# Decoder layer: the high-part passes of two products put first, and the last output tile cut in a half and two quarters

### What is the reference?

```python
x = x + attn(layernorm(x), Wq, Wk_down, Wv_down, Wk_up, Wv_up, Wo)       # 32 heads, 8 KV heads, causal
x = x + fake_quant(layernorm(x)) @ fake_quant(ctx)                       # ctx: 1024 x 1024 per batch
h = layernorm(x)
q = h @ Wq_w.T; scores = q @ keys.T                                      # router, 64 experts
top_vals, top_idx = top_k(scores, 16); gate = scatter(softmax(top_vals)) # 16 of 64
z = h @ A_w.T                                                            # 512 columns, 8 per expert
x = x + ((z.reshape(.., 64, 8) * gate[..., None]).reshape(.., 512) @ B_w.T) * 2
```

### What does the change do?

Three places. The first down product (pair 0, `hp` 0) waits for the high parts of its two tiles, makes its eight high-high and its eight low-weight passes, waits for the low parts and makes the other eight. The first tile's z, which came after the router product in two parts of 12 passes around the score product, begins as soon as the high parts of h are there, with 16 passes; then the wait for the low parts, the router product, three passes, the score product, and five passes. The last tile's second half of the output is made in two products of 256 columns in two banks, each is added by itself, and the tile is stored in three DMAs (512, 256 and 256 columns) in place of one. No pass is left out or added.

```diff
@@ sync
                 if i >= 2:
                     t = i - 2
-                    sp.wait_ge(out_done, 2 * t + 2)
-                    sp.dma_start(out[t], x_sb[:, t, :]).then_inc(stored, 16)
-            sp.wait_ge(stored, 16 * TT)
+                    if t < TT - 1:
+                        sp.wait_ge(out_done, 2 * t + 2)
+                        sp.dma_start(out[t], x_sb[:, t, :]).then_inc(stored, 16)
+                    else:
+                        for n, (lo, hi) in enumerate(((0, HALF), (HALF, HALF + HALF // 2), (HALF + HALF // 2, DIM))):
+                            sp.wait_ge(out_done, 2 * t + 1 + n)
+                            sp.dma_start(out[t][:, lo:hi], x_sb[:, t, lo:hi]).then_inc(stored, 16)
+            sp.wait_ge(stored, 16 * (TT + 2))
@@ vector
+            def last_quarters():
+                t = TT - 1
+                for n, bank in enumerate((X_BANK[1], H_BANK[0])):
+                    at = slice(HALF + n * HALF // 2, HALF + (n + 1) * HALF // 2)
+                    dve.wait_ge(out_full, 2 * t + 2 + n)
+                    nc.vector.scalar_tensor_tensor(x_sb[:, t, at], ps[:, bank, 0:HALF // 2], gate_scale[:, t:t + 1],
+                                                   x_sb[:, t, at], ALU.mult, ALU.add).then_inc(out_done, 1)
...
-                if 0 <= i - 2 < TT:
+                if i - 2 == TT - 1:
+                    last_quarters()
+                elif i >= 2:
                     out_add(i - 2, 1)
@@ tensor
+            def split_parts(out_, pairs, passes, start, stop):
+                steps = [(i, j, lhs, rhs) for i, j in passes for lhs, rhs in pairs]
+                for n, (i, j, lhs, rhs) in enumerate(steps):
+                    ins = nc.tensor.matmul(out_, lhs(i), rhs(j), start=start and n == 0,
+                                           stop=stop and n == len(steps) - 1)
+                return ins
...
-                    if hp == 0:
+                    if hp == 0 and pair > 0:
                         pe.wait_ge(ht_lo, 4 * (pair + 1))
                     if pair == 0:
                         pe.wait_ge(wo_lo, hp + 1)
...
-                    ins = split_product(ps[:, DOWN_BANK[hp], part * 2 * P:(part + 1) * 2 * P],
-                                        [(lambda i, k=k: wo_sb[:, hp, i, k * P:(k + 1) * P],
-                                          lambda j, k=k: h_block(b, k // 4)[:, j, k % 4, at:at + 2 * P])
-                                         for k in range(KT)])
+                    out_ = ps[:, DOWN_BANK[hp], part * 2 * P:(part + 1) * 2 * P]
+                    pairs = [(lambda i, k=k: wo_sb[:, hp, i, k * P:(k + 1) * P],
+                              lambda j, k=k: h_block(b, k // 4)[:, j, k % 4, at:at + 2 * P]) for k in range(KT)]
+                    if pair == 0 and hp == 0:
+                        pe.wait_ge(ht_hi, 4)
+                        split_parts(out_, pairs, ((0, 0), (1, 0)), True, False)
+                        pe.wait_ge(ht_lo, 4)
+                        ins = split_parts(out_, pairs, ((0, 1),), False, True)
+                    else:
+                        ins = split_product(out_, pairs)
...
+            def last_quarters():
+                t = TT - 1
+                pe.wait_ge(out_done, 2 * t)
+                pe.wait_ge(x_added, 2 * TT)
+                for m_, bank in enumerate((X_BANK[1], H_BANK[0])):
+                    at = slice(m_ * HALF // 2, (m_ + 1) * HALF // 2)
+                    split_product(ps[:, bank, 0:HALF // 2],
+                                  [(lambda n, k=k: z_t[:, t % 2, n, k * P:(k + 1) * P],
+                                    lambda m, k=k: b_parts[m][:, 2 * k + 1, at]) for k in range(BT)]
+                                  ).then_inc(out_full, 1)
...
+            def first_scores():
+                pe.wait_ge(h3_hi, 2)
+                pe.wait_ge(wq_lo, 7 * (CYCLES - 1) + 11 + KT // 2)
+                z0 = ps[:, z_bank(0), :]
+                split_parts(z0, z_pairs(0, range(KT)), ((0, 0), (0, 1)), True, False)
+                pe.wait_ge(h3_lo, 2)
+                pe.wait_ge(router_lo, 1)
+                router(0)
+                split_parts(z0, z_pairs(0, range(3)), ((1, 0),), False, False)
+                score_product(0)
+                split_parts(z0, z_pairs(0, range(3, KT)), ((1, 0),), False, True).then_inc(z_done, 1)
...
             turn_h3()
-            scores(0)
+            first_scores()
             for i in range(2, TT + STEPS_AHEAD):
...
                 out_product(i - 2, 0)
                 if i == TT:
                     turn_z()
-                out_product(i - 2, 1)
+                if i - 2 < TT - 1:
+                    out_product(i - 2, 1)
+            last_quarters()
```

More of the change, by code:

```diff
@@ L2017, in turn_z, with z_pairs, router @@
                 ins.then_inc(z_turned, 1)
-            def z_part(t, tiles):
[L2020 to L2032, removed]
+            def last_quarters():
[8 more added lines that the diff above has]
+                                  ).then_inc(out_full, 1)
+            def z_pairs(t, tiles):
+                return [(lambda n, k=k: h3_t[:, t % 2, n, k * P:(k + 1) * P],
+                         lambda m, k=k: a_sb[:, m, k // 2, (k % 2) * HALF:(k % 2 + 1) * HALF]) for k in tiles]
+            def z_part(t, tiles):
+                return split_product(ps[:, z_bank(t), :], z_pairs(t, tiles), start=tiles[0] == 0, stop=tiles[-1] == KT - 1)
+            def router(t):
                 for n in range(2 * KT):
@@ L2040, in scores, with score_product @@
                 ins.then_inc(r_done, 1)
+            def score_product(t):
+                pe.wait_ge(r_copied, t + 1)
+                nc.tensor.matmul(ps[:, SMALL_BANK, S_COL:S_COL + EXPERTS], r_q[:, t % 2, :], keys_sb[:, :],
+                                 start=True, stop=True).then_inc(s_done, 1)
+            def first_scores():
[9 more added lines that the diff above has]
+                split_parts(z0, z_pairs(0, range(3, KT)), ((1, 0),), False, True).then_inc(z_done, 1)
+            def scores(t):
+                pe.wait_ge(h3_landed[t % 2], h3_dmas(t))
+                pe.wait_ge(s_copied, t)
+                router(t)
                 if t == 1:
@@ L2046, in scores @@
                 z_part(t, range(0, KT // 2))
-                pe.wait_ge(r_copied, t + 1)
-                nc.tensor.matmul(ps[:, SMALL_BANK, S_COL:S_COL + EXPERTS], r_q[:, t % 2, :], keys_sb[:, :],
-                                 start=True, stop=True).then_inc(s_done, 1)
+                score_product(t)
                 z_part(t, range(KT // 2, KT)).then_inc(z_done, 1)
             turn_h3()
-            scores(0)
+            first_scores()
             for i in range(2, TT + STEPS_AHEAD):
```

### What did one profiled run look like?

How to read it: one execution, slowest core, us unless ns; L and a number is a source line. 1 busy time by engine, 2 the same in 40 slices (tenths; PEclk the granted TensorE clock), 3 DMA queues, 4 the chain that set the end, 5 groups by cost and what they waited for, 6 DMA issues and landing times.

```text
span 1100.5 us, 19648 instructions
## 1 busy us (share of the span) xinstructions
PE 1064.6 (97%) x6229; PEld 568.3 (52%) x6236; DVE 905.9 (82%) x1861; ACT 530.8 (48%) x1081; POOL 407.9 (37%) x423
## 2 busy tenths in 40 slices
PE   6999989999999999999999999999999999969998
PEld 5976544555555555555555555555555554434443
DVE  7979588988797878788888888787978799888973
ACT  5665465555444545454545455454445454233420
POOL 2239555544343435344342444353434233000000
PEclk9999999999999999999999999999999999989999
DMA  8026156654454455454544554554445389224442
GB/s 318 11 96 237 52 101 149 147 141 96 126 136 114 99 138 138 107 131 114 136 101 118 133 119 113 132 124 114 107 118 138 81 195 248 90 44 84 104 97 86
DMA packets 229601, 135.74 MB, mean 123 GB/s; under 512 B 200112, under 2 KB 202288, under 8 KB 228656
## 3 DMA queue, kind: packets, MB, share of 16 engines
q1 hardware_dynamic: 229552, 135.11, 48.5%
HBM read 68.23 MB, written 17.83 MB: 78 GB/s over the span
## 4 chain that ended last, share of the span: by engine, by line
PE 86%; DVE 8%; ACT 2%; issue 2%; DMA 1%; POOL 1%; POOLq 0%; DVEq 0%; ACTq 0%; SPq 0%
PE ps L1712 82%; PE ps L1965 2%; ACT prob L1042 1%; DVE prob L1435 1%; DVE wo_sb L1196 1%; DVE h_b L1196 1%; PE ps L2036 1%; PE ps L1726 1%; DMA wq_sb<-wo_in 1%; DVE x_sb L1417 1%; DVE prob_t L1196 1%; DVE o_t L1196 0%; DVE wq_sb L1196 0%; DVE prob_s L1196 0%; DMA prob_t<-prob_s 0%
## 5 line engine op out<-in xcount | busy, mean ns | idle before, releaser
L767 POOL TENSOR_SCALAR prob<-prob,row_inv 128x128 f32<-128x128 f32 (+3 forms) x256 | 198.9, 796 | 442.3 <-DVE row_inv L1406 442.3
L1712 PE MATMUL ps<-wo_sb,o_t 128*128 128x512 f16 x1536 | 351.7, 379 | 1.8 <-DVE x_sb L1417 1.7
L1712 PE MATMUL ps<-h_b,wq_sb 128*128 128x512 f16 x1524 | 346.3, 382 | 0.0
L1042 ACT ACTIVATE prob<-prob,neg_max 128x128 f32<-128x128 f32 (+3 forms) x256 | 140.6, 550 | 223.8 <-DVE neg_max L1441 223.8
L1712 PEld LDWEIGHTS ps<-h_b,wq_sb 128*128 128x128 f16 x1524 | 148.8, 99 | 179.1 <-issue 5.9
L1712 PEld LDWEIGHTS ps<-wo_sb,o_t 128*128 128x128 f16 x1536 | 147.1, 98 | 170.5 <-DVE x_sb L1417 5.8
L1417 DVE SCALAR_TENSOR_TENSOR x_sb<-ps,x_sb 128x512 f32<-128x512 f32 x256 | 174.4, 686 | 51.4 <-PE ps L1712 50.4
L1712 PE MATMUL ps<-prob_t,v_sb 128*128 128x128 f16 (+2 forms) x960 | 115.9, 273 | 7.0 <-DMA prob_t<-prob_s 7.0
L1712 PE MATMUL ps<-k_t,q_t 128*128 128x512 f16 (+3 forms) x768 | 114.8, 299 | 0.2
L1435 DVE CUSTOM_DVE_ANT_0 prob<-ps,mask 128x512 f32<-128x512 f32 (+3 forms) x256 | 110.3, 484 | 2.3 <-issue 1.6
L1712 PEld LDWEIGHTS ps<-prob_t,v_sb 128*128 128x128 f16 x960 | 83.2, 98 | 36.9 <-DMA prob_t<-prob_s 7.9
(11 more groups left out here) (147 smaller groups left out, 1140.8 us busy)
## 6 DMA issues: line engine op xcount, KB each, us to landing
wq_in<-in_wq SPq DMA_DIRECT2D x64, 256.0 KB, 3.5
wo_in<-in_wo SPq DMA_DIRECT2D x32, 512.0 KB, 3.9
side_in<-in_ctx SPq DMA_DIRECT2D x16, 512.0 KB, 4.3
kv_parts<-wo_sb SPq DMA_DIRECT2D x7, 1024.0 KB, 5.4
x_sb<-in_x SPq DMA_DIRECT2D x8, 512.0 KB, 9.4
ctx_quantised<-side_out SPq DMA_DIRECT2D x16, 256.0 KB, 2.9
h_b<-ctx_quantised SPq DMA_DIRECT2D x2, 2048.0 KB, 10.6
out<-x_sb SPq DMA_DIRECT2D x8, 512.0 KB, 2.9
```

The costliest lines, as they stand in the source:

```text
L767: ins = nc.gpsimd.tensor_scalar(at, at, row_inv[:, u % 2, q:q + 1], S_P, ALU.mult, ALU.mult)
L1042: ins = nc.scalar.activation(at, at, ACT.Exp, bias=neg_max[:, n % 2, q:q + 1], scale=SOFTMAX, accum_out=row_sum[:, n % 2, q:q + 1])
L1712: ins = nc.tensor.matmul(out_, lhs(i), rhs(j), start=start and n == 0, stop=stop and n == 3 * len(pairs) - 1)
```

### How fast was the old version?

| what | value |
|---|---|
| time, median of 3 runs | 1102.18 us (1101.66 to 1102.24) |
| the profiled execution's own time | 1102.29 us |
| its span | 1100.5 us |
| mean granted TensorE clock | 0.994 |
| PE (TensorE matmul) busy | 1064.6 us, 97% of the span |
| DVE (VectorE) busy | 905.9 us, 82% |
| ACT (ScalarE) busy | 530.8 us, 48% |
| PE's waits between 30 and 950 us, all | 11.2 us |
| store of an output tile (512 KB), issue to landing | 2.9 us, median of 8 |
| granted clock from 988.6 to 994.0 us | 0.61 |
| twelve z passes in the chain of waits, at 988.72 us and at 1006.15 us | 4.74 and 2.70 us |

### Did it help?

Change in run time: -0.3%.

| | before | after |
|---|---|---|
| time, median | 1101.88 us (7 runs, 1101.37 to 1103.70) | 1098.36 us (7 runs, 1097.25 to 1099.52) |
| the profiled execution's own time | 1102.29 us | 1098.86 us |
| its span | 1100.5 us | 1097.1 us |

The ratio is 0.997 with a 95% interval of 0.9959 to 0.9982: 3.3 us faster (2.0 to 4.5 us; the two medians differ by 3.5 us).

The account below looks back on a forecast made before the run. TensorE, busy 97% of the span, was taken as the bound, so time comes only from its few waits and what follows its last matmul. 0.6 + 0 + 1.2 = 1.8 us off 1102.18, with a little for the clock: 1100.2 us, range 1098.9 to 1101.4.

Parts of the forecast that it names:

- the part that the prediction counted as zero: First tile's z: begins at 967.67 us instead of 968.57, but the next product waits for a DMA transpose; 0 us gained.
- this outcome: Stretch between 975 and 987 us, last stage: may as well come out at full clock; time then near 1098.3 us.
- bad case: 975 to 987 us: clock falls, twelve passes cost 4.74 us not 2.70, no start gain, half the end's: 1103.6 us.
- The end: Last output tile: shorter last addition, and last store of 128 KB landing 0.8 to 1.0 us sooner; together 1.2 us off.
- The start: First down product: TensorE starts 0.75 us sooner on high parts, most of it reaching the end; 0.6 us off.

### Why was the prediction wrong?

The main cause of the measured 3.3 us is where TensorE's half clock falls. In the last stage the first tile, tile 0, has 24 z passes. In the old order twelve of them come after its score product, in the new order five, as sixteen go ahead of the router product and three ahead of the score product. This moved the half clock off tile 1's 28 router and z matmuls, for which the chain waits, and it is the part that the prediction counted as zero. With this part alone the kernel took 1099.43 us against 1101.66 us, 2.3 us less (1.3 to 3.2 us). The step that failed was this: TensorE would be done with tile 0's z sooner, but nothing is won, because the next product, tile 2's quantised one, waits for a DMA transpose anyway. The wait is as it said: that product starts at 980.02 us after a wait of 0.29 us for the transpose, before at 979.81 us after 0.32 us. (The forecast read it off the weight loads, 979.58 us and 0.58 us.) TensorE was done only 0.2 us sooner, since the last five z passes ran at half clock: counted from the moment when TensorE begins to turn (transpose) tile 0's h, they ended after 13.4 us, before it was 13.6 us. What the step missed is what the new order does to TensorE's clock. Before, the granted clock was 0.50 from 986 to 990 us, and tile 1's sixteen router and twelve z passes took 1.89 and 4.74 us. Afterwards the half clock lies between 977 and 984 us, on five z passes and on a product that has 1.8 us to spare, and the two groups take 1.07 and 2.70 us: 2.9 us less in the profiled executions. The prediction did name this outcome, in half a sentence beside its bad case and with 1098.3 us for it, but it took it for a coin toss and left it out of the sum and of the range. That 1098.3 us is within 0.1 us of the measured median is luck in part: it counts 0.6 us for an earlier start of which the profiled execution kept nothing, and 2.0 us for the twelve z passes without the 0.8 us of the sixteen router passes.

It is no coin toss, as far as the profiled executions show it. In the three with the old order and no filling, tile 1's twelve passes took 4.74, 4.79 and 3.33 us; in all three with the new order 2.7 us. From the turn of tile 0's h to tile 1's score product the old order took 27.5, 27.4 and 26.1 us, the new order 24.5, 24.6 and 24.5 us. And it was not the earlier begin. The new order begun as late as before took 24.5 us for that stretch, and 24.6 us begun early: nothing of the earlier begin is left there. The earlier begin with twelve passes on either side of the score product, as in the old order, took 25.7 us. The times of whole kernels agree with this but are less sharp: 1.5 us faster (0.3 to 2.8 us) for the new order begun late, and 0.4 us faster (from 1.8 us faster to 0.9 us slower) for the earlier begin with the old split.

That the clock is the cause, and not z being ready sooner, shows in what VectorE does: it multiplies tile 0's z by its gate at 981.29 us before and at 981.73 us after, in both 15.4 us after tile 0's h is turned (965.90 and 966.35 us), and tile 1's router product begins 20.9 and 20.8 us after it. Only the rate of the 28 matmuls differs. It also shows in the kernel before by itself. Each execution has a mean granted clock on record: of its 55 executions beside the experiments, the eight at 0.991 or 0.992 took 1103.04 to 1104.02 us, the four at 0.997 took 1099.16 to 1099.59 us, and the median of those at 0.994 is 1101.71 us. The 29 executions of the three kernels with the new order all lie between 0.993 and 0.995. And with the old order kept and fourteen additional matmuls put into the 3.6 us for which TensorE waited, the kernel did more and was 1.4 us faster (0.3 to 2.6 us). That is less than the 2.9 us at stake, and its one trace doesn't show why it was faster: there the half clock came ahead of the additional matmuls.

That trace, and the one of the earlier begin with the old split, show a second price of the old order. When the half clock comes as early as tile 0's score product, the twelve z passes behind it take 5.30 us, VectorE waits 1.12 us for them before it can gate z, and tile 1's transpose is 1.1 us late. (With the additional matmuls tile 1's router product began another 1.2 us later, when they were through.) The old order therefore pays either way in the five traces: 1.2 us against the new order where all of the half clock came early, 1.5 us where it was divided, 2.9 to 3.0 us where it fell on tile 1, and 2.3 us with the additional matmuls. How often each happens was not measured, as only one execution of each kernel has a trace.

Half clock comes behind or in thin stretches: the 3.6 us wait before, the 3.25 us wait at 976.80 us after. After a wait of 2.4 us ahead of tile 0's score product the clock stayed at 1.00 before, and was at 0.50 in the new order begun late. It doesn't come at one fixed place of the program either. In the kernel before and in the one where only the last output tile was changed, TensorE has the same work and the same waits (1.35 and 1.58 us) around the turn of tile 0's h; in the one the clock falls at 969 us and the router product takes 1.59 us, in the other it stays at 1.00 and the product takes 1.07 us. The Trainium skill, in "TensorE: Matmul & The Clock Gate", Part 1, says that the gate follows how busy TensorE has recently been and that its watch runs free of the kernel's start. The trace agrees with the first by these waits; the second would explain the two placements, and no run here shows it by itself.

The end was right in kind and a little too large: 1.2 us forecast, 0.9 us measured with this part alone (interval from 0.1 us slower to 1.9 us faster), and 3.8 to 2.9 us behind the last matmul in the trace. The 24 narrow passes cost what the twelve wide ones did. The addition of 256 columns took 0.48 us where 0.43 us was estimated. From the end of the last addition to the end of the span it is 0.65 us less, where 0.8 to 1.0 us was estimated; the store of 128 KB landed in 1.9 us where 512 KB takes 2.9 us. "DMA: Bandwidth & Descriptors" of the Trainium skill, in its section on the anatomy of one DMA, which is about DMAs issued by GpSimd, has a fixed cost of about 2 us that is mostly waiting for completion. These stores are issued by SyncE, and the trace is close to it: 1.9 us for 128 KB and 2.0 us for 256 KB.

The start was right about where the time is won and too sure that it stays. 0.6 us was forecast; alone it gave 1.1 us by the ratio and 0.7 us by the medians, with an interval from nothing to 2.3 us. TensorE did begin 0.57 us sooner, where 0.75 us was forecast. But the first 48 passes take 5.41 to 8.30 us from execution to execution of kernels that are alike up to there, and where they are fast TensorE soon waits 0.55 us for the third tile's layernorm, and the earlier begin is lost. In the profiled execution after the change TensorE turned the third tile at 20.89 us against 22.42 us, a lead of 1.5 us, and had it turned into a lag of 0.4 us by the last stage. What turned it is a second stretch of half clock, with a granted clock of 0.58 from 178 to 182 us, which the profiled execution before doesn't have. The score product of attention that began at 174.24 us before began at 172.89 us after, still 1.35 us ahead; the next one began at 184.94 and 185.41 us, 0.5 us behind. The same work took 10.7 us before and 12.5 us after. Five of the six experimental kernels have that stretch as well, at 12.5 to 12.6 us, four of them without the new start, so it is not the change's doing; that the profile before lacks it is chance as far as known.

The parts measured alone add up to 4.3 us, the whole gave 3.3 us (2.0 to 4.5 us): within the uncertainty of each.

### What carries over to other kernels?

Where TensorE's clock falls after idle stretches, moving work ahead of a wait can change the time even when the next product can't start sooner: ask which passes will then run at half clock, and whether they have slack. Put the work so that little stands between the thin stretch and the next thing that the chain needs, here five passes in place of twelve ahead of VectorE's gating. A stretch of half clock that the profile before shows on the chain is a term of the sum with a price (2.9 us here), not a risk beside it. And one trace shows one placement of the half clock, so compare several, each counted from the same event shortly before the place of the change; a gain below 1 us at one end of a kernel can't be read off the span of a single execution.

### What did the runs show of the hardware?

- The same work took another placement of the half clock from execution to execution: in kernels alike up to there it fell at 969 us in one and at 977 us in another, the turn of tile 0's h being at 965.90 and 966.99 us.
- The same first 48 matmuls of 256 columns, at the same place of the kernel and with the granted clock given as 1.00 throughout, took 8.10, 7.43, 7.21, 7.38, 5.41 and 8.30 us in six kernels that are alike up to there. At the start of a kernel the granted clock in the rows is not enough to tell TensorE's rate; the spacing of the matmuls is.
- Stretches of half clock also come in the attention part, where TensorE waits up to 3.0 us for a DMA transpose. Here are 178 to 182 us, PEclk third from the end, before and then after; work and order there are the same in both.

```profile
178.00:182.00 4.00, 3.88 (x26) 2.28 (x27) 3.97 (x12) 2.00 (x5) 2.67 (x3) 1.00 0.30 117
```

```profile
178.00:182.00 4.00, 4.00 (x17) 1.88 (x15) 3.45 (x11) 3.15 (x8) 1.45 (x2) 0.58 0.22 51
```

- The kernel before itself ranged from 1098.93 to 1104.02 us over its 55 runs beside the experiments, the slowest at a mean granted clock of 0.991. At 0.994 alone it still ranged from 1098.93 to 1102.81 us: the mean doesn't say where the half clock lay.
